# Routing, slot placement and scatter of the first token chunks moved into the attention stage, and the causal mask products dropped there

## The edit

The causal mask goes into the operands: 26 more rows of `stack` (strips of 10 positions) subtract a huge number from whole strips above the diagonal, the two identity-times-mask products of each step go, and GpSimd sets what is left above the diagonal in the two diagonal blocks to zero after the exponential. Places are found chunk by chunk from running tables (seen, over, limit, base), so a chunk no longer waits for the counts of all. Layernorms, logits, places and scatters of chunks 0 and 1, and the layernorms and logits of chunk 2, are issued between the steps of attention; the routing stage keeps the choice, places and scatter of chunk 2, all of chunk 3, and the shared experts, now unrolled without a loop. Row maxima have 2 PSUM banks instead of 3, exponentials 10 buffers instead of 16, all 16 fills of `slots_in` are issued during attention, the bf16 parts of q and k lie by sequence in DRAM, and the split of the shared weights moves from GpSimd to ScalarE and VectorE.

```diff
-STACK = SHIFT + PARTS
+STEP = 10
+EDGES = -(-P // STEP)
+STACK = SHIFT + PARTS + 2 * EDGES
...
-HELD = 2 * HALF
-S_BANKS, T_BANKS = 3, 2
+HELD = HALF + 2
+S_BANKS, T_BANKS = 2, 2
 AT_BLOCK, AT_ADD = 1, 4
+SCATTER_AT = (29, 30, 31, 32, 35, 37, 38, 42, 43, 45, 46, 47, 48, 49, 50, 51)
...
+def reachable(g):
+    return (NE + (g + 1) * CHUNK * TOPK // P) * P
...
+    def scatter(self, pool, xs, scattered, g, n):
+        i, k = g * TPC + n // TOPK, n % TOPK
+        self.nc.gpsimd.indirect_dma_start(
+            out=xs[0:reachable(g), :], out_offset=bass.IndirectOffsetOnAxis(self.slots[:, i, k:k + 1], 0),
+            in_=self.y[:, i, :], in_offset=None).then_inc(scattered[g], 16)
...
+    def tables(self, dve, link, g):
+        nc, scan = self.nc, self.scan
...
+        dve.wait_ge(self.ranks_done, self.picked(g))
+        link(nc.vector.tensor_tensor(new[:, N_SEEN, :], old[:, N_SEEN, :], self.counts, ALU.add))
...
+    def find_places(self, dve, link, g):
...
+        link(nc.vector.tensor_tensor(moved[:], self.ranks, every(limit), ALU.is_ge))
+        link(nc.vector.tensor_tensor(moved[:], moved[:], every(gap), ALU.mult))
+        link(nc.vector.scalar_tensor_tensor(moved[:], self.ranks, 1.0, moved[:], ALU.add, ALU.add))
+        nc.vector.tensor_tensor(moved[:], moved[:], every(here), ALU.add).then_inc(self.ranks_read, 1)
+        dve.wait_ge(self.ranks_read, self.picked(g))
...
-            src = qk_dram[side, k, at:at + z - r, :, seq * S:(seq + 1) * S]
-            sp.dma_start(stack[r * HD:z * HD, u % ROOM, side, :, :],
-                         src.rearrange("r (c j) l -> (r c) j l", c=HD)).then_inc(in_loaded[u % ROOM], 16)
-FILL_FIRST, FILL_AT = 7, 4
-def stage_attention(chip, vpad, qk_dram, stack, consts, y, ident, fill, ins):
+            src = qk_dram[side, k, seq, at:at + z - r, :, :]
+            sp.dma_start(stack[r * HD:z * HD, u % ROOM, side, :, :].rearrange("p j l -> p (j l)"),
+                         src.rearrange("r (c j) l -> (r c) (j l)", c=HD)).then_inc(in_loaded[u % ROOM], 16)
...
+FILL_AT, FILL_TWO = 1, 5
+MERGED = NCH - 1
+CYCLE = 2 * HALF * CHUNK // S
+ROUTE_AT = LAST_ADD - (NCH - 1) * CYCLE + 1
+def chunk_at(i, offset, chunks):
+    g, left = divmod(i - ROUTE_AT - offset, CYCLE)
+    return g if left == 0 and 0 <= g < chunks else -1
...
+                def zero(n):
+                    pool.wait_ge(exped, n + 1)
+                    ends = probT[:, n % HELD, :].rearrange("p (m l) -> p m l", l=P)[:, 0:3:2, :]
+                    nc.gpsimd.affine_select(ends, ends, [[0, 2], [1, P]], ALU.is_ge, 0.0, base=0,
+                                            channel_multiplier=-1).then_inc(zeroed, 1)
+                for i in range(-LEAD * HALF, LAST_ADD + 1):
+                    n = i + LEAD * HALF
+                    if 0 <= i < STEPS:
+                        zero(i)
+                    if n % HALF == AT_BLOCK and 0 < n // HALF <= UNITS:
+                        split(n // HALF - 1)
+                    for kind, offset in ((OF_Y, 1), (OF_X, 7)):
+                        g = chunk_at(i, offset, MERGED)
+                        if g >= 0:
+                            router.deviations(pool, chain, kind, g)
+                    for j, offset in enumerate(SCATTER_AT):
+                        g = chunk_at(i, offset, MERGED - 1)
+                        if g >= 0:
+                            if j == 0:
+                                pool.wait_ge(router.slots_ready, g + 1)
+                                pool.wait_ge(t["xs_clear"][g], len(range(BLANKS)[blanks_for(g)]) * 16)
+                            router.scatter(pool, xs, t["scattered"], g, j)
...
-                    nc.tensor.matmul(dst[:, 0:S], k[:, 0:P], q, start=True, stop=False, skip_group_check=True)
-                    nc.tensor.matmul(dst[:, 0:P], identb[:], mask[:], start=False, stop=True,
-                                     skip_group_check=True)
-                    nc.tensor.matmul(dst[:, S:3 * P], k[:, P:S], q[:, P:S], start=True, stop=False,
-                                     skip_group_check=True)
-                    nc.tensor.matmul(dst[:, S:3 * P], identb[:], mask[:], start=False, stop=True,
+                    nc.tensor.matmul(dst[:, 0:S], k[:, 0:P], q, start=True, stop=True, skip_group_check=True)
+                    nc.tensor.matmul(dst[:, S:3 * P], k[:, P:S], q[:, P:S], start=True, stop=True,
                                      skip_group_check=True).then_inc(turned, 1)
...
-                    pe.wait_ge(exped, (u + 1) * HALF)
+                    pe.wait_ge(zeroed, (u + 1) * HALF)
...
+                    g = chunk_at(i, 11, MERGED)
+                    if g >= 0:
+                        router.turn(pe, g, 0)
+                    g = chunk_at(i, 14, MERGED)
+                    if g >= 0:
+                        router.turn(pe, g, 1)
+                    g = chunk_at(i, 17, MERGED)
+                    if g >= 0:
+                        if g == 0:
+                            pe.wait_ge(router.split_done, 2)
+                        router.score(pe, g)
+                    g = chunk_at(i, 22, MERGED - 1)
+                    if g >= 0:
+                        if g == 0:
+                            pe.wait_ge(route_loaded, 64)
+                        router.rank(pe, g)
...
-                        act.wait_ge(pv_done, n // HALF - 1)
+                        act.wait_ge(pv_done, (n - HELD) // HALF + 1)
...
+                    g = chunk_at(i, 0, MERGED)
+                    if g >= 0:
+                        dve.wait_ge(y_ready, 2 * g + 2)
+                        router.stats_of(dve, link, y, g)
...
+                    g = chunk_at(i, 23, MERGED - 1)
+                    if g >= 0:
+                        router.tables(dve, link, g)
+                    g = chunk_at(i, 24, MERGED - 1)
+                    if g >= 0:
+                        router.add_up(dve, link, g)
+                    g = chunk_at(i, 26, MERGED - 1)
+                    if g >= 0:
+                        router.find_places(dve, link, g)
+                    g = chunk_at(i, 27, MERGED - 1)
+                    if g >= 0:
+                        router.find_slots(dve, link, g)
...
+                router.set_power(pool)
+                router.deviations(pool, link, OF_Y, LAST)
+                pool.wait_ge(t["xs_clear"][OPEN], len(range(BLANKS)[blanks_for(OPEN)]) * 16)
+                pool.wait_ge(router.slots_ready, router.picked(OPEN))
+                for n in range(2):
+                    router.scatter(pool, xs, scattered, OPEN, n)
+                router.deviations(pool, link, OF_X, LAST)
+                for n in range(2, TPC * TOPK):
+                    router.scatter(pool, xs, scattered, OPEN, n)
+                pool.wait_ge(t["xs_clear"][LAST], len(range(BLANKS)[blanks_for(LAST)]) * 16)
+                pool.wait_ge(router.slots_ready, router.picked(LAST))
+                for n in range(TPC * TOPK):
+                    router.scatter(pool, xs, scattered, LAST, n)
...
+                step(0)
+                router.rank(pe, OPEN)
+                step(1)
+                router.turn(pe, LAST, 0)
+                step(2)
+                router.turn(pe, LAST, 1)
+                step(3)
+                router.score(pe, LAST)
+                step(4)
+                step(5)
+                router.rank(pe, LAST)
+                for n in range(6, STEPS):
+                    step(n)
...
+                router.padding(dve, link)
+                router.stats_of(dve, link, y, LAST)
+                router.chain_of(dve, link, OF_Y, LAST)
+                router.take_logits(dve, link, OPEN)
+                router.find_best(dve, link, OPEN)
+                router.choose(dve, link, OPEN)
+                split(0)
+                router.add(dve, link, LAST)
+                router.stats_of(dve, link, x, LAST)
+                router.chain_of(dve, link, OF_X, LAST)
+                router.tables(dve, link, OPEN)
+                router.add_up(dve, link, OPEN)
+                router.find_places(dve, link, OPEN)
+                split(1)
+                router.find_slots(dve, link, OPEN)
                 step(0)
...
+        alibi[rows, 1, :, cols] = (strip == edge)[:, None, :]
+        alibi[rows, 0, :, cols] = np.where(strip < edge, -BIG, 0.0)[:, None, :]
```

More of the change, by code:

```diff
@@ L197, in _ @@
                     side, k = blk // KD, blk % KD
-                    sp.dma_start(qk_dram[side, k, :, :, c * CHUNK:(c + 1) * CHUNK].rearrange("r p t -> p r t"),
-                                 parts[:, n % PARTBUFS, :, :]).then_inc(qk_stored[n % PARTBUFS], 16)
+                    for b in range(FSEQS):
+                        sp.dma_start(qk_dram[side, k, c * FSEQS + b, :, :, :].rearrange("r p l -> p r l"),
+                                     parts[:, n % PARTBUFS, :, b * S:(b + 1) * S]
+                                     ).then_inc(qk_stored[n % PARTBUFS], 16)
                     if n == NB + 1:
@@ L409 @@
 FIRST_UNITS = 4
-HELD = 2 * HALF
```

(258 more changed lines are left out.)

499 lines of the change are left out of this document (268 added, 231 removed).

## What the kernel has to compute

```python
scores = einsum('bqhd,bkhd->bhqk', q, k) * scale
scores = where(causal, scores + slopes * (k_pos - q_pos), finfo.min)
attn = softmax(scores, -1)
out = einsum('bhqk,bkhd->bqhd', attn, v) @ w_proj + b_proj
x = x + layernorm(out)
flat = layernorm(x).reshape(2048, 256)
logits = flat @ router_w                       # 64 experts
_, topk_idx = top_k(logits + router_bias, 4)
p = softmax(logits)[topk_idx]; p = p / p.sum(-1)
routed = sum_e p_e * (silu(flat @ wg_e) * (flat @ wu_e)) @ wd_e     # f = 64
shared = sum_s (silu(flat @ swg_s) * (flat @ swu_s)) @ swd_s        # h = 256
x = x + layernorm(routed + shared)
```

## The kernel as it stood

| | before |
| --- | --- |
| time, median of 3 (lowest to highest) | 1431.07 us (1429.03 to 1434.6) |
| profiled execution, its own time | 1430.49 us |
| span of that execution, mean granted TensorE clock | 1428.7 us, 0.896 |
| busy TensorE, VectorE, ScalarE, GpSimd | 81%, 59%, 43%, 26% of the span |
| indirect transfers into the slots, first and last start | 290.8 and 371.8 us |
| exponentials of attention, first and last start | 91.9 and 217.3 us |

### Its profile

One profiled execution on the slowest core, in us unless ns is written; L12 is line 12 of the kernel. 1 busy time (PEld: TensorE's weight loads), 2 busy tenths in 40 slices (PEclk: granted clock), 3 DMA queues, 4 the chain that ended last, 5 costly groups with the idle time before them and its releaser, 6 DMA issues. The chain is left out here.

```text
span 1428.7 us, 25302 instructions
## 1 busy us (share of the span) xinstructions
PE 1161.4 (81%) x9096; PEld 971.3 (68%) x9096; DVE 849.8 (59%) x2116; ACT 616.3 (43%) x1411; POOL 372.5 (26%) x467
## 2 busy tenths in 40 slices
PE   6579993951398999046769999999999999998896
PEld 5447762841287899034646888888888888886775
DVE  6468877761243676367646656666666676664364
ACT  5334544210132344045654454455455444553464
POOL 3321113467300044667214103200510050000111
PEclk9879997585598999577789999999999999999998
DMA  6826625222107986435334233322442332222001
GB/s 167 169 76 162 217 69 206 110 82 105 48 0 306 418 308 225 144 109 173 124 99 110 84 94 122 95 75 81 135 139 83 103 105 82 81 69 79 0 16 45
DMA packets 92054, 175.59 MB, mean 123 GB/s; under 512 B 12246, under 2 KB 44246, under 8 KB 89238
## 3 DMA queue, kind: packets, MB, share of 16 engines
q1 hardware_dynamic: 85660, 156.96, 33.9%
q0 software_dynamic: 6272, 17.05, 3.9%
HBM read 112.69 MB, written 61.08 MB: 122 GB/s over the span
## 5 line engine op out<-in xcount | busy, mean ns | idle before, releaser
L2018 ACT ACTIVATE decay<-masked,negcum 128x128 f32<-128x128 f32 x512 | 164.0, 391 | 241.2 <-issue 156.6
L2123 DVE COPY cT<-pcT 128x512 f32<-128x512 f32 x128 | 88.4, 691 | 174.7 <-PE pcT L1942 174.7
L1953 PEld LDWEIGHTS pcb<-cT,bT 128*128 128x128 f32 x1024 | 134.4, 191 | 10.6
L1953 PE MATMUL pcb<-cT,bT 128*128 128x128 f32 x1024 | 135.3, 275 | 0.0
L1880 POOL TENSOR_TENSOR wh<-wraw,none 128x512 fp32r<-128x512 f32 x32 | 35.2, 1099 | 318.9 <-DMA wraw<-in_w_bc 245.8
L1942 PE MATMUL pbT<-xh,wh 128*128 128x512 f32 x256 | 111.9, 437 | 0.8 <-POOL wl L1883 0.8
L2082 DVE TENSOR_TENSOR mixT<-pcb,decay 128x512 f32<-128x512 f32 x128 | 88.5, 692 | 22.8 <-PE pcb L1953 22.4
L1942 PE MATMUL pcT<-xh,wl 128*128 128x512 f32 x256 | 100.6, 393 | 0.0
L1942 PE MATMUL pbT<-xl,wh 128*128 128x512 f32 x256 | 100.1, 391 | 0.0
L1942 PE MATMUL pbT<-xh,wl 128*128 128x512 f32 x256 | 100.0, 390 | 0.0
L1942 PE MATMUL pcT<-xh,wh 128*128 128x512 f32 x256 | 99.7, 390 | 0.0
(11 more groups left out here) (348 smaller groups left out, 3027.5 us busy)
## 6 DMA issues: line engine op xcount, KB each, us to landing
cumrow<-ssm_cum SPq DMA_DIRECT2D x128, 256.0 KB, 3.3
slots_in<-blank SPq DMA_DIRECT2D x16, 1024.0 KB, 11.1
xg<-slots_in SPq DMA_DIRECT2D x32, 512.0 KB, 6.3
slots_out<-yg SPq DMA_DIRECT2D x32, 512.0 KB, 3.7
weights<-in_expert_quads SPq DMA_DIRECT2D x16, 768.0 KB, 10.1
wraw<-in_w_bc SPq DMA_DIRECT2D x32, 256.0 KB, 3.7
qk_parts<-parts SPq DMA_DIRECT2D x16, 384.0 KB, 2.7
stack<-qk_parts SPq DMA_DIRECT2D x32, 192.0 KB, 3.6
```

What stands on the lines that cost most here:

```text
L1953: last = nc.tensor.matmul(pcb[n % 2][:, o], bT[:, n % 2, o], cT[:, n % 2, o], start=True, stop=True)
L2018: last = nc.scalar.activation(decay[:, n % 2, o], masked[:, n % 2, o], ACT.Exp, bias=negcum[:, c * TPC + i, head:head + 1])
L2123: nc.vector.tensor_copy(cT[:, n % 2, :], pcT[:]).then_inc(c_out, 1)
```

## Expected

Attention was taken as bound by TensorE, then VectorE after the change; -107 behind attention, +30 in it and +20 for stalls made about -57, so 1375 us, 8 in 10 within 1340 to 1420.

## On the chip

The edit cost 0.99% of the run time.

| | before | after |
| --- | --- | --- |
| time, median of 10 runs each (lowest to highest) | 1430.75 us (1425.81 to 1434.6) | 1444.44 us (1440.45 to 1449.65) |
| ratio to before, 95% interval | | 1.0099 [1.0081, 1.0117] |
| span of the profiled execution, mean granted clock | 1428.7 us, 0.896 | 1441.7 us, 0.891 |

What follows compares the result with a forecast made beforehand.

Steps and rivals of the forecast that it cites:

- Attention, forecast to grow by 30 us, and by 20 more for stalls: Between attention's steps: 40 us of VectorE work moves in, giving about 160 for 130, some 30 later; 20 more for stalls.
- The routing stage, forecast to fall by 107 us: Behind attention: 16 shared steps (75 us), 15 start, 25 scatter stalls, about 115 us instead of 222, a gain of 107.
- The mask products, forecast to free 15 us of TensorE: In attention: two mask products fewer a step free some 15 us of TensorE time; VectorE then limits.
- The way to the other side: In attention: each of the 32 scatters starves TensorE's instructions, attention grows by 110 us, total 1440 us; slower given 0.09.

## Review

### Why the prediction was wrong

The forecast was 1375 us: 107 us less behind attention, against 30 us more in attention and 20 us for stalls there. Measured were 1444.44 us, 13.7 more than before: the routing stage gave back 81.7 us and began 96.5 us later.

**The main cause.** Attention already kept VectorE busy 89.6 of 116.7 us beside a TensorE that was busy 110.6, and the change gave VectorE 45.9 us more of work in the same queue. With the routing issued behind the last step, and the rest of the change kept, attention took 127.0 us; with 45.7 us of VectorE additions whose results nothing uses at the steps where the routing had stood, and no matrix product or wait for another engine, it took 174.4. So VectorE's work alone lengthens attention by 47.4 us, one for one: VectorE sat idle 36.7 us without the additions and 38.4 with them. While VectorE does the extra work, TensorE runs out of score banks (the PSUM banks in which VectorE finds the row maxima) and stops: its waits for maxima rose from 6.1 to 29.7 us. When TensorE then does its value products and projections, VectorE waits, 23.4 us without the additions and 26.8 with them. TensorE's granted clock fell as well, and how much of the growth is due to that was not separated. With three banks in the kernel before it was the same: 41.5 us longer for 43.7 us of work. All this holds for the steps at which the work was queued; whether the same work queued just where VectorE waits would have found room, no run shows. Together with the rest, attention grew from 116.7 to 202.9 us, and that was more than the routing stage gave back.

**Attention, forecast to grow by 30 us, and by 20 more for stalls.** This step failed. It set VectorE's 103 us busy, 40 of new work and some 17 of waits against the 130 us of the stretch, as if VectorE could fill its gaps, and took only what was above 130 as growth. The start of the routing stage moved back by 96.5 us and not by 50. By the runs, 47.4 of it is VectorE's own work. 16.8 belongs to the scatters (attention was that much shorter with them moved behind it), 10.4 to what came along (attention without routing, 127.0 against 116.7 us; in the kernel before, two score banks alone cost 3.3 and the mask part alone 5.7). 7.2 lies before the first reciprocal, where the trace shows VectorE waiting 10.3 us for the router's constants behind other transfers in a queue; no run took this wait away. 3.0 lies behind attention. The last 11.7 is what is left: the routing's products, its passes on ScalarE, the waits of its chains. It was not divided further, and the split takes the parts as additive.

**The routing stage, forecast to fall by 107 us.** It fell by 81.7. 222 us were counted as behind attention, but the stage began only at 230.3 us: 206.1 was there to shorten, and 15 us of attention had been counted on the wrong side. What remained took 124.4 us against a forecast of 115. The direction was right; the two sizes together were off by 25 us.

**The mask products, forecast to free 15 us of TensorE.** The size was near, but nothing came of it. In the timeline before, at full clock, the product behind a mask product starts 0.05 to 0.06 us after it, which makes about 15 us for all 256 (an estimate):

```profile
150.74 0.22 PE L540 MATMUL pst<-mask,identb 128*128 128x128 bf16 x1
150.80 0.22 PE L542 MATMUL pst<-stack 102*128 102x128 bf16 x1
150.86 0.22 PE L544 MATMUL pst<-mask,identb 128*128 128x128 bf16 x1
150.91 0.22 PE L527 MATMUL ps<-stack 99*128 99x128 bf16 x1
```

With the mask part alone in the kernel before, TensorE's busy time in attention fell by 4.2 us, attention grew by 5.7 us (in an execution 4.7 us above the median), and the whole took 1429.39 us, ratio 0.9998 [0.998, 1.0016]. From unit 5 on, VectorE waited 15.0 us for scores instead of 7.5, TensorE waited 5.4 us for the row maxima that come by way of GpSimd, which now also zeroes, and the granted clock fell from 1.00 to 0.94. Which of these ate up the gain was not separated.

**The way to the other side, starvation by the 32 scatters in attention, 1440 us.** The time came out near it, by another mechanism, which is luck. Moving these scatters away shortened attention by 16.8 us, not 110, and made the whole slower, 1457.04 us. The stall exists: at the end of attention ScalarE and VectorE waited 12.2 and 11.4 us for no engine while scatters were issued back to back, and 14.0 of the 16.8 us were won in these last units. Up to unit 12, where zeroings stand between the scatters, it hardly showed: moving them away won 2.7 us.

**Two score banks,** which the forecast did not price, cost 3.3 us in attention by themselves and nothing that shows in the whole (1430.03 us, ratio 1.0011 [0.9996, 1.0027]). The Trainium skill, "Perfetto Trace Analysis", section Matmuls, says that rotating through PSUM banks lets the evacuation of one group overlap the next group's products. Here a third bank was worth these 3.3 us while VectorE had time, and with the additions it did not keep attention from growing by 41.5 us.

### What to carry to other kernels

Before work is moved under a stage, add it to the busy time of the engine that takes it there and ask whether that engine trades buffers with the bounding one: here two engines at 77% and 95% that hand each other small buffers left no gap at the steps where the work was put, and it added its whole length. Ask also at which steps that engine waits, and put the work there; whether this would have helped here was not measured. Count the saving from where the later stage really begins. A product taken from the busiest engine can be worth nothing, as the mask products here: look for the waits that replace it.

### What the runs showed of the hardware

TensorE's clock fell through work put on another engine: in attention's units 5 to 12 it was granted 1.00 with the routing behind, 0.76 with the unused VectorE additions alone, 0.74 with the change. TensorE was then waiting for maxima between its groups of products, up to 3.9 us at a time with the additions and 3.7 us with the change, and parts of it ran at 1.2 instead of 2.4 GHz. In the change the logit products of chunk 0 follow each other 0.11 us apart at 190.4 us and 0.21 us apart at 193.1 us; in the five microseconds before them TensorE had made short groups of products with waits of up to 1.3 us. The Trainium skill, "TensorE: Matmul & The Clock Gate", section HAM oscillation, tells of a kernel whose waits for DMA between groups of products bring the clock down in every round. The trace agrees in so far as the clock fell with more waiting (1.00 to 0.76 with no product added), though the waits here were for VectorE.

GpSimd's 128 zeroings took 0.41 us each with the routing behind attention (the longest 0.42), and 0.51 us in the mean with the additions on VectorE (the longest 1.40). In the kernel before, which zeroes nothing, the additions lengthened attention as well, so the longer zeroings are not needed for that.

Scatters on GpSimd went with waits of other engines for nothing that the profile names: 37.7 us at once on ScalarE before, in the routing stage, and 12.2 us after, at the end of attention. The profile does not say what these waits were for.
